# Router for all tiles at once behind attention, lists of token numbers, shared blocks on both sides of the experts, and seven unread products per batch

**Trace summary.** How to read it: one execution, slowest core, us unless ns; L and a number is a source line. 1 busy time by engine, 2 the same in 40 slices (tenths; PEclk the granted TensorE clock), 3 DMA queues, 4 the chain that set the end, 5 groups by cost and what they waited for, 6 DMA issues and landing times.

```text
span 1166.8 us, 31809 instructions
## 1 busy us (share of the span) xinstructions
PE 979.6 (84%) x10399; PEld 821.0 (70%) x10400; DVE 662.4 (57%) x1475; ACT 635.1 (54%) x1505; POOL 317.8 (27%) x440
## 2 busy tenths in 40 slices
PE   3787778787787778712999999999999998999997
PEld 2565555565565556511899899899899897888886
DVE  4788888888888888823432332332332332555455
ACT  2766666666666666601655555555555554544542
POOL 5244444444444444330000000000000002345433
PEclk9989999989999999855999999999999999999999
DMA  4333223223333332115211111111111103334333
GB/s 133 112 115 102 94 94 97 92 87 97 99 99 99 99 96 88 51 45 177 79 42 54 48 42 54 48 41 54 51 39 54 53 27 100 100 100 126 119 106 100
DMA packets 84089, 96.71 MB, mean 83 GB/s; under 512 B 9416, under 2 KB 77648, under 8 KB 84048
## 3 DMA queue, kind: packets, MB, share of 16 engines
q1 hardware_dynamic: 73296, 75.01, 20.6%
q0 software_dynamic: 6144, 16.79, 4.5%
q10 hardware_dynamic: 4608, 4.37, 1.2%
HBM read 60.74 MB, written 35.39 MB: 82 GB/s over the span
## 4 chain that ended last, share of the span: by engine, by line
PE 44%; DMA 4%; DVE 3%; issue 1%; SPq 1%; ACT 1%; ACTq 1%; POOL 0%; DVEq 0%; POOLq 0%
PE ps L83 14%; PE ps L85 14%; PE ps L84 14%; DMA xg<-xnt_dram 2%; PE ps L1125 1%; DMA out<-og 1%; DMA b_sb<-in_b 1%; DVE og L1089 1%; SPq L888 0%; DVE cg L1086 0%; DVE cg L1081 0%; ACTq L930 0%; SPq L873 0%; ACT a L972 0%; ACT a_h L978 0%
## 5 line engine op out<-in xcount | busy, mean ns | idle before, releaser
L949 ACT ACTIVATE a<-ps,b_sb 128x256 f32<-128x256 f32 x312 | 130.5, 472 | 159.3 <-PE ps L85 156.8
L403 ACT ACTIVATE p<-ps,mx 128x128 f32<-128x128 f32 x512 | 144.0, 398 | 121.9 <-DVE mx L484 121.9
L83 PE MATMUL ps<-xbt_h,w_h 128*128 128x256 f16 x624 | 171.0, 274 | 4.6 <-DVE xbt_l L1041 4.6
L84 PE MATMUL ps<-xbt_l,w_h 128*128 128x256 f16 x624 | 171.0, 274 | 0.0
L85 PE MATMUL ps<-xbt_h,w_l 128*128 128x256 f16 x624 | 171.0, 274 | 0.0
L83 PE MATMUL ps<-w_h,a_h 128*128 x624 | 170.1, 273 | 0.1
L84 PE MATMUL ps<-w_l,a_h 128*128 x624 | 170.1, 273 | 0.0
L85 PE MATMUL ps<-w_h,a_l 128*128 x624 | 170.1, 273 | 0.0
L914 POOL COPY ig<-pos_all 128x1 uint32 (+1 forms) x64 | 8.7, 179 | 516.8 <-DMA ydisp<-og 452.6
L1041 DVE TENSOR_TENSOR xbt_l<-ps,xbt_h 128x512 f16<-128x512 f32 x39 | 27.0, 691 | 209.0 <-ACT xbt_h L954 209.0
L1045 DVE TENSOR_TENSOR a_l<-a,a_h 128x2048 f16<-128x2048 f32 x39 | 89.4, 2292 | 83.9 <-ACT a_h L958 83.9
(11 more groups left out here) (195 smaller groups left out, 2765.6 us busy)
## 6 DMA issues: line engine op xcount, KB each, us to landing
stage<-in_w SPq DMA_DIRECT2D x32, 512.0 KB, 3.6
xb<-xdisp SPq DMA_DIRECT2D x39, 256.0 KB, 2.7
ydisp<-og SPq DMA_DIRECT2D x39, 256.0 KB, 2.2
xs<-in_x SPq DMA_DIRECT2D x32, 128.0 KB, 2.1
cs<-in_ctx SPq DMA_DIRECT2D x32, 128.0 KB, 2.1
xr<-in_x SPq DMA_DIRECT2D x32, 128.0 KB, 2.1
x_dram<-x SPq DMA_DIRECT2D x32, 128.0 KB, 3.5
xnt_dram<-xnt SPq DMA_DIRECT2D x32, 128.0 KB, 1.7
```

Source lines behind the costliest of these rows:

```text
L83: eng.matmul(out, stationary[0], moving[0], start=start, stop=False)
L84: eng.matmul(out, stationary[0], moving[1], start=False, stop=False)
L403: ins = act.activation(p[par][:, n, :], ps[:, g, i * P:(i + 1) * P], ACT.Exp, bias=mx[par][:, n:n + 1])
L949: ins = act.activation(a32[:, f * R:(f + 1) * R], h_ps(f), ACT.Silu, scale=1 / WSCALE, bias=b1_sb[:, bass.ds(own_e * FB + f, 1)])
```

**Old kernel.**

| quantity | value |
|---|---|
| measured time | 1167.44 us (1167.31 to 1167.47) |
| profiled execution | 1168.58 us |
| its span | 1166.8 us |
| PE busy | 979.6 us (84%) |
| DVE busy | 662.4 us (57%) |
| ACT busy | 635.1 us (54%) |
| POOL busy | 317.8 us (27%) |
| the twelve small DVE instructions of the router of a batch that the change takes out of the step, sum of their means | 2.17 us |
| scatter of 128 rows to their experts (POOL), mean | 1.024 us |
| gather of 128 rows from the experts' output (POOL, shared stage), mean | 1.203 us |
| `a_l<-a,a_h` of a block (DVE), mean | 2.30 us |

**Task.**

```python
x = x + tanh(g_xattn) * attention(layernorm(x), ctx, ctx)      # 16 heads of 16, weights 256x256, biases
h = layernorm(x).reshape(4096, 256)
probs = softmax(h @ Wg)                                         # 8 experts
vals, idx = top_k(probs, 2)
cw = zeros(4096, 8).at[arange(4096)[:, None], idx].set(vals / (sum(vals) + 1e-9))
act = silu(einsum('th,ehf->tef', h, W1) + b1)                   # f = 1024
y = einsum('tef,efh->teh', act, W2) + b2
moe = einsum('te,teh->th', cw, y) + 0.1 * (silu(h @ Ws1 + bs1) @ Ws2 + bs2)
x = x + tanh(g_ffn) * moe
```

**Patch.**

- The per-batch router goes. A step keeps only the eight logits of a batch, and the order of each engine's list in a step is new: scores first, then seven unread products (before: ten, in another place), then the first transposes of the same batch; query and key projections are made two batches ahead, between transposes and value products. One probability buffer replaces two, and its space and that of the transposed probabilities is in the part of the expert weights that is not yet filled.
- During attention, 20 chunks of weights are split (four of the shared network, 16 of the experts) instead of 32; 16 more chunks are split in the stage behind.
- The stages of experts and shared groups become one list of 55 blocks: 8 shared, 39 of experts, 8 shared. In the first of them DVE makes the routes of all 32 tiles at once, with the rank from two matmuls over all tiles.
- Rows are no longer scattered. 64 indirect stores put 4-byte token numbers in a list; a block reads its 256 numbers and GpSimd gathers the 256 rows by them in two indirect loads.
- The last 8 blocks each complete the output of two groups, with eight gathers.

```diff
 NSTEP = TOPK * T // R + E - 1
-NDUMMY = E
-ROWS = E * REGION + NDUMMY * R
+ROWS = E * REGION + R
+NFRONT = NG // 2
+NBACK = NG - NFRONT
+NBLK = NG + NSTEP
+SCHUNK = 4
+EARLY = E * KB // 2 * 2
+SPARE_MM = 7
+LATE = 2 * E * KB - EARLY
 VW = DH + 1
-SPARE_MM = 10
 
 
...
-        p = two("p", [P, NH, P])
-        bias32, bias_l = (p[i][0:2, 0:4 * D // P, :].rearrange("r h k -> r (h k)") for i in range(2))
+        LATE_AT = EARLY * F
+        late = [tile[:, LATE_AT:] for tile in (*v["w1_hl"], *v["w2_hl"])]
+        PB, TB = NH * P * 4, 4 * P * 2
+        assert PB <= E * KB * F * 2 - LATE_AT and 2 * GRP * TB <= E * KB * F * 2 - LATE_AT
+        p = late[0][:, 0:PB].bitcast(F32).rearrange("p (h k) -> p h k", h=NH)
...
+                    pool.tensor_scalar(xn[o][:], xs[o][:], mv1[o][:, 0:1], rs1[o][:],
                                        ALU.subtract, ALU.mult).then_inc(xn_ready, 1)
-                b = t - 3
-                if live(b, NB):
-                    pool.wait_ge(xn2_ready, b + 1)
-                    wait_apart(pool, spare, pos_ready, b + 1)
-                    for k in range(TOPK):
-                        pool.indirect_dma_start(
-                            out=v["xdisp"], out_offset=bass.IndirectOffsetOnAxis(pos[1 - par][:, k:k + 1], 0),
-                            in_=xn2[1 - par][:], in_offset=None).then_inc(scattered[1 - par], 16)
-            steps(pool, FIRST, LO, HI, LAST, step)
...
             def expo(b, par, g):
                 act.wait_ge(smax, GRP * b + g + 1)
-                if g == 0:
-                    wait(act, pt_mm, GRP * (b - 1))
+                wait(act, pt_mm, GRP * (b - 1) + g + 1)
                 for i in range(4):
                     n = 4 * g + i
-                    ins = act.activation(p[par][:, n, :], ps[:, g, i * P:(i + 1) * P], ACT.Exp, bias=mx[par][:, n:n + 1])
+                    ins = act.activation(p[:, n, :], ps[:, g, i * P:(i + 1) * P], ACT.Exp, bias=mx[par][:, n:n + 1])
...
             def attend(b, g, par):
                 pe.wait_ge(pt_ready, GRP * b + g + 1)
+                if g == 0:
+                    wait(pe, on_ready, b)
+                    pe.wait_ge(v_ready, b + 1)
...
+                    pe.wait_ge(qk_ready, b + 1)
+                    wait(pe, pt_ready, GRP * (b - 1) + GRP)
+                    for d in range(KB):
+                        for i, j in ((0, 0), (0, 1), (1, 0)):
+                            for g in range(GRP):
+                                r = slice(32 * g, 32 * g + 32)
+                                ins = pe.matmul(ps[:, g, D * d:D * d + D], q[par][i][r, d, :],
+                                                km[par][j][r, d, :, :].rearrange("p i k -> p (i k)"),
+                                                start=(i == j), stop=(i == 1))
+                                if d == KB - 1 and i == 1:
+                                    ins.then_inc(s_mm, 1)
...
-                if live(t - 2, NB) or live(t - 3, NB):
-                    wait(pe, lr_ready, t - 2)
-                b = t - 3
-                if live(b, NB):
-                    pe.wait_ge(route_ready, b + 1)
-                    pe.matmul(rank_ps, before[:], mask[1 - par][:], start=True, stop=False)
-                    ins = pe.matmul(rank_ps, ones[:], msum[1 - par][:], start=False, stop=True)
-                    if not live(t - 2, NB):
-                        ins.then_inc(lr_mm, 1)
-                if live(t - 2, NB) and live(t + 1, NB):
-                    pe.wait_ge(acts_ready, t + 2)
-                    for _ in range(SPARE_MM):
-                        pe.matmul(t0, wa[0][:, WV, 0, 0:P], acts[1 - par][0][:].rearrange("p n k -> p (n k)"),
-                                  start=True, stop=True)
...
+                b = t - 4
                 if live(b, NB):
                     pe.wait_ge(xnt_ready, b + 1)
...
+                if live(t, NB):
+                    wait(pe, on_ready, t)
+                    for i in range(SPARE_MM):
+                        pe.matmul(ps[:, 4, :], ones[:], wa[0][:, 0:2, :, :].rearrange("p w k d -> p (w k d)")[:, 0:512],
+                                  start=True, stop=True)
+                    turn(t, 0)
+                b = t - 1
+                if live(b, NB):
+                    pe.wait_ge(on_ready, b + 1)
+                    wait(pe, x2_ready, b)
+                    for k in range(KB):
+                        ins = pe.transpose(ot_ps[:, k, :], on[:, k * P:(k + 1) * P], ident[:])
+                    ins.then_inc(ot_mm, 1)
...
+                b = t + 2
+                if live(b, NB):
+                    pe.wait_ge(xn_ready, b + 1)
+                    pe.wait_ge(in_loaded[par], 32 * half(b, par) + 32)
+                    wait(pe, qk_ready, b)
+                    for k in range(KB):
+                        pe.transpose(turn_ps[:, k, :], xn[par][:, k * P:(k + 1) * P], ident[:])
+                    for k in range(KB):
+                        ins = pe.transpose(turn_ps[:, KB + k, :], cs[par][:, k * P:(k + 1) * P], ident[:])
+                    ins.then_inc(acts_mm, 1)
+                if live(t, NB):
+                    turn(t, 1)
...
+                if live(t, NB):
+                    attend(t, 0, par)
+                    turn(t, 2)
...
+                b = t + 2
+                if live(b, NB):
+                    pe.wait_ge(acts_ready, b + 1)
+                    project(b, par, 0, WQ)
+                if live(t, NB):
+                    turn(t, 3)
+                    attend(t, 2, par)
+                b = t + 2
+                if live(b, NB):
+                    project(b, par, KB, WK).then_inc(qk_mm, 1)
+                if live(t, NB):
+                    attend(t, 3, par)
...
+            for n in range(NB):
+                for k in range(TOPK):
+                    pool.indirect_dma_start(
+                        out=v["tdisp"], out_offset=bass.IndirectOffsetOnAxis(pos_list[:, n, k:k + 1], 0),
+                        in_=token_no[:, n:n + 1], in_offset=None).then_inc(listed[n % 2], 16)
+            pool.wait_ge(null_stored, 16)
...
+            def step(j, par, inner):
+                b = j + 2
+                if is_expert(b):
+                    wait(pool, xbt_mm, b - NFRONT - 1)
+                    wait_apart(pool, spare, tokg_loaded[par], 16 * half(b - NFRONT, par) + 16)
+                    for i in range(GB):
+                        pool.indirect_dma_start(
+                            out=xb[par][:, i, :], out_offset=None, in_=v["xrow"],
+                            in_offset=bass.IndirectOffsetOnAxis(tokg[par][:, i:i + 1], 0)).then_inc(xb_loaded[par], 16)
...
+            def choose():
+                logits = v["logits"][:]
+                then(dve.tensor_reduce(lmax, logits, AX, ALU.max))
+                dve.tensor_tensor(rest, logits, each(lmax), ALU.subtract).then_inc(logit_shifted, 1)
+                dve.wait_ge(pool_const, 7)
+                dve.wait_ge(prob_ready, 1)
+                then(dve.tensor_reduce(top1, prob, AX, ALU.max))
+                then(dve.tensor_tensor(hit, prob, each(top1), ALU.is_equal))
+                then(dve.tensor_tensor(hit, hit, all_tiles(rank_e[:]), ALU.mult))
+                then(dve.tensor_reduce(key1, hit, AX, ALU.max))
+                then(dve.tensor_tensor(one1, all_tiles(rank_e[:]), each(key1), ALU.is_equal))
+                then(dve.scalar_tensor_tensor(out=rest, in0=one1, scalar=-4.0, in1=prob, op0=ALU.mult, op1=ALU.add))
+                then(dve.tensor_reduce(top2, rest, AX, ALU.max))
+                then(dve.tensor_tensor(hit, rest, each(top2), ALU.is_equal))
...
+                    dve.tensor_tensor(b_[:, s:, :], a_[:, s:, :], a_[:, 0:NB - s, :], ALU.add)
+                    then(dve.tensor_copy(b_[:, 0:s, :], a_[:, 0:s, :]))
+                    a_, b_ = b_, a_
+                then(dve.tensor_copy(cnt[:], a_[:, NB - 1, :]))
+                then(dve.tensor_tensor(b_, a_, tot_ps, ALU.subtract))
+                then(dve.tensor_tensor(rowno, rank_ps, b_, ALU.add))
+                then(dve.tensor_tensor(rowno, rowno, all_tiles(exprow[:]), ALU.add))
+                for k, one in enumerate((one1, one2)):
+                    then(dve.tensor_tensor(hit, rowno, one, ALU.mult))
+                    then(dve.tensor_reduce(pick[:, :, k], hit, AX, ALU.add))
+                dve.tensor_copy(pos_list[:], pick).then_inc(list_ready, 1)
...
+            def weighted(unit, g):
+                for k in range(TOPK):
+                    if k:
+                        dve.wait_ge(og_self, og_count[0])
+                    for i in range(GB):
+                        dve.scalar_tensor_tensor(out=og[unit % 2][:, i, :], in0=yg[unit % 2][:, TOPK * i + k, :],
+                                                 scalar=gate_all[:, g * GB + i, k:k + 1], in1=og[unit % 2][:, i, :],
+                                                 op0=ALU.mult, op1=ALU.add).then_inc(og_self, 1)
+                        og_count[0] += 1
```

(156 more changed lines are left out.)

1025 lines of the change are left out of this document (474 added, 551 removed).

**Effect.** Change in run time: +5.2%.

The changed kernel takes 1227.29 us (median of 4 runs, 1224.75 to 1229.94), the kernel before 1167.38 us beside it: a ratio of 1.0516, 95% interval 1.0492 to 1.0539, so 5.2% slower, where 1065 us (1033 to 1100) had been predicted. The profiled execution took 1226.85 us.

A forecast was written before the change was run, and what follows sets the result against it. It took attention to be bound by the order in which engines wait, and the blocks behind by PE; 1167 - 77 (attention) - 30 (hole) - 10 (tighter shared groups) + 15 (standstill) = 1065 us, range 1033 to 1100.

The forecast's parts named there:

- the eight shared blocks fill the hole between the stages: Between attention and experts: eight shared blocks run where PE idles, gaining about 30 us, less 15 us standstill for expert rows.
- the list stores, 66 us, hidden behind 84 us of shared blocks: After the routes: 64 list stores at 1.02 us each take 66 us, within the front blocks' 84 us.
- The seven products stand where PE has to wait for maxima and exponentials anyway.: In each attention batch: the seven unread products only fill PE's existing wait, so no time was charged for them.
- 12.6 us per batch instead of 15.0, 77 us saved: In attention: the remaining loop takes 12.6 us per batch; 32 times 2.4 us is 77 us saved.
- The relief of DVE: In attention: removed router operations and other DVE work bring DVE from 12.8 to about 10.6 us busy per batch.
- the eight last blocks: At the end: eight gathers in a last block, 9.6 us, nearly fill it.
- the experts' blocks at PE's pace: In the expert stage: blocks stay bound by PE, at 10.92 us a block, with no gain there.
- the two gathers per expert block hidden: In the expert blocks: two gathers a block, 2.4 us, hide.
- The rival named for "slower", 1200 us: Batches take 16 us (+32 us) and lists and gathers hold experts as long as front blocks gain: about 1200 us; slower: 0.02.

**Why the prediction was wrong.**

**The main causes, of nearly equal size: 4-byte list entries side by side in memory (48 us), and seven unread products that lie on the path of every batch (47 us).** The change made the kernel 60 us slower, 1227.3 against 1167.4 us. With the list entries 64 bytes apart it takes 1179.1 us, without the unread products 1179.9 us, and with 64-byte entries and without the products 1145.8 us, 1.7% faster than before.

**The list.** In the list that replaces the scattered rows, 64 indirect stores write 128 token numbers of 4 bytes each, and the numbers of one expert lie one behind the other. While these stores run, every transfer beside them is slow: 512 KB of weights land in 10.7 us (median) and 128 KB of rows in 15.8 us, against 4.9 and 4.8 us when the same number of stores write their 4 bytes 64 bytes apart. That change of layout alone takes the kernel from 1227.3 to 1179.1 us; 64-byte entries give 1179.3 us, and no list stores at all 1173.2 us. The eight shared blocks that the change puts ahead of the experts live on such transfers (1 MB of expert weights, 256 rows and a load and store of partial output per block), so rounds of 29.2 and 31.7 us stand where a block needs 10.5 us of PE.

The page "DMA: Bandwidth & Descriptors" of the Trainium skill, section "Specifications", says that transfers under 512 bytes make the DMA engine read, modify and write. Taken as a cost of the payload alone, that would make 4 bytes apart as costly as 4 bytes together, and the measurement decides against it: 1179.1 against 1227.3 us. A small payload is not enough; what costs is where it lies. By what mechanism (engines that wait for one another on one stretch of memory, the offset of an entry within its 64 bytes, or something else) no run shows.

**Step: the eight shared blocks fill the hole between the stages, for about 30 us of gain, less 15 us of standstill for the first expert rows.** The hole is there, and the blocks were put in it, but this step took for granted that they run at PE's pace because "weights and rows are there already". Only the shared weights and the first two groups of rows are. From the scores of the last batch to the first expert product the kernel before took 64.5 us; the sum expected 64.5 + 84 - 30 + 15 = 133.5 us, measured were 217.0, a miss of 83.5 us. Of it, 45.3 us go with the neighbouring 4-byte writes (171.7 us with the entries apart). Earlier requests by SyncE, with the list stores left as they were, saved 31 us of the same stretch (185.8 us): its list puts store, chunk and rows end to end, and so multiplies what a slow landing costs.

**Term: the list stores, 66 us, hidden behind 84 us of shared blocks.** In the other 38 us of that stretch the stores themselves are the first limit. The term counted 1.02 us a store. With the entries apart the 64 stores took 98.5 us, 79.3 busy and 0.30 us before each but the first, and they, not the blocks, end the stretch: 53.8 us from the last scores until the routes are made and the first store starts, 98.5 us of stores, and 19.4 us through list, gather and transposes to the first expert product (15 were allowed for), which is 171.7 us. A second limit lies just behind them: without any list stores the kernel took 1173.2 us and the stretch 165.3, only 6 us less, and there the chain runs over the blocks' rounds and over nine paddings of the list, which keep SyncE from 566 to 575 us from asking for the next rows. What the stretch would take with both limits gone no run shows. What the stores did to other transfers had no term in the sum at all.

**Step: "The seven products stand where PE has to wait for maxima and exponentials anyway."** False. Their place is free of waits: the exponentials of two groups were done at 331.09 us and the transposes began at 332.38, right behind the products, and ACT idled 1.92 us for them. PE's wait, 2.47 us, stands earlier, for a low part that DVE makes behind a chunk, the softmax sum and two maxima. Without the products the changed kernel takes 1179.9 us instead of 1227.3 and a batch 12.90 instead of 13.97 us, although the granted clock then falls from 0.90 to 0.84. The page "TensorE: Matmul & The Clock Gate" of the Trainium skill, in the section "HAM oscillation — how this bites in real kernels", says that a PE that waits between bursts starts the next one at the lower clock; the trace agrees (without the products four transposes behind the wait took 1.09 us, later ones of the batch 0.61), and the runs add that keeping it busy on the path of the batch costs more than the clock returns.

**Term: 12.6 us per batch instead of 15.0, 77 us saved.** Attention was only 22 us shorter, a miss of 55 us. Of it, 33 us are the seven products (13.97 against 12.90 us a batch, over 31 batches), and 9 us are the 0.30 us by which 12.90 lies above the 12.6, a figure for which the prediction gives no sum. The rest is the other side of the difference: over all its batches the kernel before took 14.8 us, not the 15.0 of the stretch that was read (7 us), its first scores came 3 us earlier, at 25.6 instead of 28.5 us, and between first and last scores lie 31 batches, not 32 (2 us). The relief of DVE was sized rightly (44.20 us busy in 60 us, which at 14.0 us a batch is 10.3 us, against 10.6 predicted).

**Term: the eight last blocks.** Predicted was that eight gathers of 1.2 us, 9.6 us, "nearly fill" a last block, so that they hide under 10.5 us of PE. From the last first-layer product of the experts to the end it took 126.3 us, where the sum had 106 (200.3 - 84 - 10), a miss of 20 us. GpSimd's timeline shows what fills it:

```profile
1117.85 0.94 POOL L960 DMA_INDIRECT yg<-ydisp,pos_all  x1 [48.75 <-DMA ydisp<-og]
1119.10 0.95 POOL L960 DMA_INDIRECT yg<-ydisp,pos_all  x1 [0.30 <-issue]
...
1157.48 1.21 POOL L960 DMA_INDIRECT yg<-ydisp,pos_all  x1 [6.22 <-DVEq L1152]
...
1216.54 0.95 POOL L960 DMA_INDIRECT yg<-ydisp,pos_all  x1 [0.30 <-issue]
```

No gather can start before the last experts' output has landed, 19.2 us into the stretch. The 64 gathers then take 99.6 us, nearly one behind the other: 72.6 us busy, 18.3 us in gaps of 0.30 us, and 8.7 us of waiting until DVE has used the buffers of a pair. That is 11.4 us a block without the waits, more than the 10.5 us of PE. The last landing, sums and store end the kernel 7.5 us later. So the gaps of 0.30 us, left out here as with the list stores, and the late start account for the miss; no run tried another arrangement of the gathers.

**What was right:** the experts' blocks at PE's pace (420.0 us from the first to the last first-layer product, 418.3 before), the two gathers per expert block hidden, DVE's relief. The rival named for "slower", 1200 us, came half true: a batch did not take its 16 us, but the lists do hold up the experts, as work of GpSimd once the entries lie apart, and as it stands more so by slowing the transfers of the blocks.

The misses add up: 83.5 us in front of the experts, 55 in attention, 20 at the end and 1.7 in the experts are 160 us of the 162 between 1065 and 1227; the other 2 lie between the profiled span, 1225.0 us, and the measured time.

**What to carry to other kernels.**

Lists of small entries that many stores write should not lie side by side: with 64 bytes of space per entry the same number of stores no longer slowed the transfers beside them, for 48 us of 1227. Work that is moved into a hole of the compute engine runs at that engine's pace only if its transfers do; look at what else uses DMA in that stretch, and at how many landings the issuing engine's list puts in a row. Cost a row of indirect transfers with the gap before each of them: GpSimd's 64 stores and 64 gathers had 0.30 us before nearly every one, 18 to 19 us in each row, and both rows ended up longer than the work they were to hide under. Products that keep the clock up are free only while their engine would wait: read from its timeline where the wait stands, for here it stood 1 us ahead of them and they delayed the batch.

**What was not expected of the hardware.**

Small writes side by side slowed transfers that had nothing to do with them, and the profile's shares do not show it: between 510 and 620 us the queue of the list stores holds 2.6% of the engines' time, yet a 128 KB store lands in 7 to 10 us instead of 1.8. Sixteen times the bytes in the same number of stores (64-byte entries) slowed nothing. And taking the seven products a batch out of attention lowered the granted clock there from 0.90 to 0.84 while the kernel became 47 us faster: the mean clock of a stretch is no measure of its speed.
